# A language-model tower on one core: the square-root chain of the small attention split in two, and one DRAM fill moved in the queue

## What was changed

The chain on GpSimd is cut in two. The first part (the two additions on the variances, and a copy of the means into a tile of its own) moves to the head of the step and releases a new semaphore `d_read1`; VectorE's overwrite of `mva` waits for that one. The second part (power, products, `d_rs1`) stays where it was. The chain of the second layer norm (`par == 3`, `d_rs3`), which is not altered, now stands ahead of the `d_based` and `d_spread` work of its step. The fill of `sorted_x` is issued before the wait for `f_zeroed`, ahead of the weights.

```diff
@@ SyncE queue
+            sp.wait_ge(empty_ready, 1)
+            sp.dma_start(sorted_x.rearrange("(p c) d -> p c d", p=P),
+                         empty.unsqueeze(1).broadcast_to([P, tiles, P + 1])).then_inc(emptied, 16)
             sp.wait_ge(f_zeroed, 1)
             sp.dma_start(f1.rearrange(...)...)
...
-            sp.wait_ge(empty_ready, 1)
-            sp.dma_start(sorted_x...).then_inc(emptied, 16)
@@ GpSimd, attend(j, par)
+                if par == 0 and on(j + 4):
+                    wait(pool, d_mv1, j + 8, own=True)
+                    pool.tensor_scalar(va2[:, :, 0], mva[:, :, 1], LN_EPS, None, ALU.add)
+                    pool.tensor_scalar(va2[:, :, 1], mva[:, :, 1], 1 + LN_EPS, LN_EPS ** 2, ALU.mult, ALU.add)
+                    pool.tensor_copy(means, mva[:, :, 0])
+                    pool.drain().then_inc(d_read1, 4)
                 if par == 3 and on(j - 4):       # d_rs3 chain: was behind the two blocks below
...
                 if on(j + 2):                    # d_based
...
                 if on(j - 1):                    # d_spread
...
                 if par == 0 and on(j + 4):
                     b = at(j + 4, 4)
-                    wait(pool, d_n2, j + 4, own=True)
-                    wait(pool, d_mv1, j + 8, own=True)
-                    pool.tensor_scalar(va2[:, :, 0], mva[:, :, 1], LN_EPS, None, ALU.add)
-                    pool.tensor_scalar(va2[:, :, 1], mva[:, :, 1], 1 + LN_EPS, LN_EPS ** 2, ALU.mult, ALU.add)
-                    pool.drain()
+                    wait(pool, d_n2, j + 4)
                     pool.tensor_tensor(rs2x, va2, neg_half[:].unsqueeze(2).broadcast_to([P, 4, 2]), ALU.pow)
                     pool.drain()
-                    pool.tensor_tensor(mr2x, rs2x[:, :, 1], mva[:, :, 0], ALU.mult)
+                    pool.tensor_tensor(mr2x, rs2x[:, :, 1], means, ALU.mult)
                     pool.tensor_tensor(s12, rs2x[:, :, 0], rs2x[:, :, 1], ALU.mult)
                     pool.drain().then_inc(d_rs1, 4)
@@ VectorE, attend(j, par)
                 if on(j + 8):
                     k = par % 4
-                    wait(dve, d_rs1, j + 8 - k, own=True)
+                    wait(dve, d_read1, j + 8 - k, own=True)
                     stats(sta[:, k], mva[:, k], H[:, at(j + 8), :]).then_inc(d_mv1, 1)
```

More of the change, by code:

```diff
@@ L272, in build @@
         dw_in, d_prep_pe, d_prep_dve = sem("dw_in"), sem("d_prep_pe"), sem("d_prep_dve")
-        d_based, d_prep_pool, d_spread = sem("d_based"), sem("d_prep_pool"), sem("d_spread")
+        d_based, d_prep_pool, d_spread, d_read1 = sem("d_based"), sem("d_prep_pool"), sem("d_spread"), sem("d_read1")
         e_dve, e_pe, e_act = sem("e_dve"), sem("e_pe"), sem("e_act")
@@ L380, in build @@
         va2, rs2x = piece(8).rearrange("p (b k) -> p b k", k=2), piece(8).rearrange("p (b k) -> p b k", k=2)
-        mr2x, s12 = piece(4), piece(4)
+        mr2x, s12, means = piece(4), piece(4), piece(4)
         rsc, mrp, vc = piece(4), piece(4), piece(4)
@@ L498, in _ @@
             sp.dma_start(cproj, io["L1_attn_c_proj"].rearrange("(c p) n -> p c n", p=P)).then_inc(late_in, 16)
-            sp.wait_ge(empty_ready, 1)
-            sp.dma_start(sorted_x.rearrange("(p c) d -> p c d", p=P),
-                         empty.unsqueeze(1).broadcast_to([P, tiles, P + 1])).then_inc(emptied, 16)
             sp.wait_ge(phase_done[1], 4)
@@ L645, in attend @@
             def attend(j, par):
-                if on(j + 2):
-                    wait(pool, d_n2, j + 3, own=True)
-                    pool.tensor_tensor(scaled[:, par % 2], n2[:, par % 2], ratio[:, at(j + 2)].broadcast_to([P, P]), ALU.mult)
-                    pool.drain()
[L650 to L655, removed]
+                if par == 0 and on(j + 4):
[4 more added lines that the diff above has]
+                    pool.drain().then_inc(d_read1, 4)
                 if par == 3 and on(j - 4):
@@ L667, in attend @@
                     pool.tensor_copy(mrstd[:, b], mrp)
+                if on(j + 2):
+                    wait(pool, d_n2, j + 3, own=True)
+                    pool.tensor_tensor(scaled[:, par % 2], n2[:, par % 2], ratio[:, at(j + 2)].broadcast_to([P, P]), ALU.mult)
+                    pool.drain()
+                    pool.tensor_tensor(named[:, at(j + 2), 0:P], scaled[:, par % 2].unsqueeze(1), ctx_bias.unsqueeze(1), ALU.add).then_inc(d_based, 1)
+                if on(j - 1):
+                    wait(pool, d_rinv, j, own=True)
+                    wait(pool, d_t3, j + 2)
+                    pool.tensor_copy(rinv2[:, (par + 1) % 2].rearrange("p (h n) -> p h n", n=DK),
+                                     rinv1[:, (par + 1) % 2].unsqueeze(2).broadcast_to([P, HEADS, DK])).then_inc(d_spread, 1)
                 if on(j - 7):
```

## What the kernel has to compute

```python
h = tok(x)                                   # embedding, layer norm
h = h + attn0(layernorm(h)); h = h + ffn0(layernorm(h)); h = h + mix1(layernorm(h))
h = h + ffn1(layernorm(h))                   # ffn1, on (64, 128, 128):
    hn = ln1(x)                              # mean and variance of every token
    q, k, v = hn @ wq + bq, hn @ wk + bk, hn @ wv + bv
    attn = softmax(q @ k.T / sqrt(16))       # per head
    x = x + (attn @ v) @ wo + bo
    h2 = ln2(x)
    return x + moe(h2)                       # 8 experts, top 2, capacity
```

## Where the time went without the edit

| what | value |
|---|---|
| time, median of 2 runs | 1919.77 us (1919.14 to 1920.4) |
| time of the profiled execution | 1921.63 us, span 1919.8 us |
| busy over the span | PE 85%, VectorE 67%, ScalarE 60%, GpSimd 49% |
| small attention, 1240 to 1580 us: busy of 340 us | PE 315.37, ScalarE 280.75, VectorE 238.95, GpSimd 196.35 |
| granted TensorE clock there (1.00 is full) | 0.90 |
| 643 to 697 us, weights and fill in flight | PE busy 22.43 of 54 us, DMA share 0.95 |
| fill of `sorted_x` | 4579.5 KB, issued at 663.7 us, 35.7 us to landing |

### One profiled run, no edit

The page is one execution under the profiler, slowest core; times in us unless marked ns, Lnnn a source line. Parts: engine busy times, 40 slices in busy tenths (PEclk is TensorE's granted clock), DMA queues, the critical chain, the costliest instruction groups (busy, mean ns, idle before and its releaser), DMA issues.

```text
span 1919.8 us, 43024 instructions
## 1 busy us (share of the span) xinstructions
PE 1629.6 (85%) x10623; PEld 1355.0 (71%) x10624; DVE 1288.6 (67%) x3678; ACT 1154.5 (60%) x3810; POOL 938.6 (49%) x1709
## 2 busy tenths in 40 slices
PE   4999999999999669999999958789999992208887
PEld 2999999999999547777777745567777771208776
DVE  6888888888888766777777756577666675104443
ACT  1666666666666437777777742588777790105554
POOL 2455555555555314444444420356555551665555
PEclk8999999999999769999999979798888896559999
DMA  6000000000000460000000000000000003113330
GB/s 202 2 0 0 0 0 0 0 0 0 0 0 1 91 76 1 1 0 0 0 0 0 1 6 0 1 12 11 11 11 11 11 18 94 40 30 48 49 45 17
DMA packets 53840, 37.90 MB, mean 20 GB/s; under 512 B 10496, under 2 KB 49564, under 8 KB 53556
## 3 DMA queue, kind: packets, MB, share of 16 engines
q1 hardware_dynamic: 41508, 30.99, 6.8%
q0 software_dynamic: 12272, 6.22, 2.4%
HBM read 22.00 MB, written 17.86 MB: 21 GB/s over the span
## 4 chain that ended last, share of the span: by engine, by line
PE 59%; DVE 11%; issue 10%; DVEq 7%; ACT 4%; POOLq 4%; POOL 3%; DMA 1%; SPq 1%; ACTq 0%
PE bank L287 20%; PE bank L1556 6%; PE bank L1580 6%; PE bank L1548 6%; PE bank L1751 4%; PE bank L1588 3%; PE bank L1771 3%; DVE parts L1158 3%; ACT bank L1402 3%; POOL sorted_x L701 2%; DVEq L1325 2%; PE bank L1763 2%; DVEq L1330 1%; POOLq L687 1%; PE bank L1757 1%
## 5 line engine op out<-in xcount | busy, mean ns | idle before, releaser
L287 PE MATMUL bank<-parts 128*128 128x512 f32 x2304 | 597.3, 404 | 15.8 <-DVE parts L1158 4.2
L287 PEld LDWEIGHTS bank<-parts 128*128 128x128 f32 x2304 | 416.3, 189 | 141.9 <-DVE parts L1158 61.3
L621 POOL TENSOR_TENSOR parts<-arena,parts 128x512 fp32r<-128x512 f32 x128 | 164.6, 1286 | 223.9 <-ACT parts L1395 223.9
L1402 ACT ACTIVATE bank<-bank,vecT 128x512 f32<-128x512 f32 x256 | 169.5, 662 | 108.9 <-PE bank L287 106.7
L1363 ACT ACTIVATE arena<-bank,small 128x128 f32<-128x128 f32 x512 | 179.8, 377 | 81.0 <-DVE small L1077 81.0
L1462 ACT ACTIVATE arena<-bank,small 128x128 f32<-128x128 f32 x512 | 179.5, 385 | 5.7 <-DVE small L1269 5.7
L713 POOL DMA_INDIRECT out<-arena x71 | 110.2, 1552 | 82.6 <-DVE arena L1341 78.8
L1169 DVE TENSOR_TENSOR bank<-bank,arena 128x512 f32<-128x512 f32 x128 | 89.2, 697 | 83.7 <-ACT bank L1402 83.6
L1370 ACT ACTIVATE arena<-bank 128x512 f32<-128x512 f32 x128 | 76.5, 598 | 112.9 <-PE bank L287 108.1
L1515 ACT ACTIVATE arena<-bank,arena 128x128 f32<-128x128 f32 x284 | 81.0, 369 | 85.1 <-PE bank L1808 85.0
L1751 PE MATMUL bank<-arena 64*128 64x256 f32 x512 | 129.5, 429 | 2.7 <-ACT arena L1462 1.9
(11 more groups left out here) (369 smaller groups left out, 3609.6 us busy)
## 6 DMA issues: line engine op xcount, KB each, us to landing
sorted_x<-empty SPq DMA_DIRECT2D x1, 4579.5 KB, 35.7
arena<-sorted_x SPq DMA_DIRECT2D x71, 64.5 KB, 1.8
out<-big SPq DMA_DIRECT2D x16, 256.0 KB, 2.3
wide<-ids_rows SPq DMA_DIRECT2D x3, 896.0 KB, 10.8
big<-in_L_ffn_w SPq DMA_DIRECT2D x1, 2048.0 KB, 9.3
con<-in_constants SPq DMA_DIRECT2D x1, 1681.5 KB, 7.0
out<-arena POOLq DMA_INDIRECT x71
sorted_x<-wide,arena POOLq DMA_INDIRECT x64, 2.3
```

Of the source, the lines that this page charges most:

```text
L287: last = eng.matmul(dst, lhs[a], rhs[b], start=start and k == 0, stop=stop and k == 2)
L621: pool.tensor_tensor(hid_lo[:, c % 4], hid[:, (c // 2) % 2], hid_hi[:, c % 4].bitcast(F32), ALU.subtract).then_inc(lo_even, 1)
L1402: act.activation(ring[c % 4][:], ring[c % 4][:], ACT.Gelu, bias=fb1[:, c:c + 1]).then_inc(gelu_done, 1)
```

## On the chip

Faster: a run takes 2.5% less time than it did.

The changed kernel takes 1871.39 us (median of 2 runs, 1870.92 to 1871.87) against 1919.77 us: ratio 0.9748, 95% interval 0.9706 to 0.979, so 48.4 us less. The execution that was profiled took 1870.92 us, its span is 1869.1 us. The forecast was 1862 us in a range of 1847 to 1882 us: the range holds the time, the point is 9 us too low.

What follows compares the result with a forecast made beforehand. The prediction took TensorE as the bound. From 1919.8 us it took 55.6 us for the cycles (60.6 less 5) and 2 us for the fill, giving about 1862 us, range 1847 to 1882 us.

Steps and rivals of the forecast that it cites:

- The stop reaches the bound, TensorE: Small attention: TensorE's output product idles 1.87 us behind VectorE's stop, then takes 0.82 us where it takes 0.50 later.
- The wait and the slow clock behind it: Small attention, every four steps: VectorE's wait for GpSimd plus the lowered clock after it cost 4.66 us a cycle together.
- 13 cycles at 4.66 us: Small attention: thirteen four-step cycles each lose 4.66 us of stop cost, 60.6 us in all.
- 5 taken off: Small attention: 5 us subtracted from the 60.6 us for cycles that don't reach 4.80 us a step.
- The 23.86 us for a cycle: Small attention: four steps with a stop cost 1410.45 - 1386.59 = 23.86 us.
- The 4.80 us for a step: End of the small attention phase, no such chain left: a step costs 4.80 us, four of them 19.2 us.
- The factors arrive in time: GpSimd's second part: factors come about 3 us after the residual rows; VectorE's next normalisation needs them a little over 4 after.
- The second layer norm's wait: VectorE's wait for the second norm, 8.6 us in 13 stops, shrinks too, mostly inside the same cycles.
- The fill, 2 us: The fill leaves a stretch where TensorE waits for VectorE and ScalarE, running where DMA is idle: 2 us gained.
- The way to the other side: Rival: wait moves from overwrite to normalisation one step later, clock drops as before, time stays 1921 us; within 2% 0.11.

## Afterwards

### Why the prediction was right in direction and range, and 9 us off

**The cause of the gain.** In the small attention VectorE stopped once in four steps, 13 times for 38.8 us, because it could not overwrite the statistics until GpSimd had finished the whole square-root chain; the change lets it go on as soon as they are read. With that split alone in the kernel before, the time was 1870.4 us, the same as with the whole change (1871.4). The stop reached the engine that sets the pace, ScalarE: before the change it waited 45.3 us for VectorE in the loop of this phase, after it for no engine, and 13 cycles of four steps went from 303.4 to 254.1 us.

**"The stop reaches the bound, TensorE": the wrong engine.** The prediction read the bound from one gap, TensorE's idle 1.87 us behind VectorE. TensorE shows no gap at all after the change, yet three further products in each of its steps, about 0.8 us, left the time at 1871.5 us. Its score products count as busy while they wait for ScalarE: 2.03 us for eight that take 1.14 us when nothing holds them. ScalarE's chain of exponentials and evictions, 4.64 us busy and 0.24 us of idle time with nothing to wait for in each step, is what the step costs; that ScalarE sets the pace is read from these rows and from TensorE's spare time, for no run loaded ScalarE itself. The forecast came to no harm by the wrong engine, because it priced the stop by the length of whole cycles and not by what TensorE loses in them: the sum came near by its method, not by its mechanism. The Trainium skill, Perfetto Trace Analysis, section Identifying the Most-Contended Engine, says that the busy share of matmuls is no good measure of how near TensorE is to its limit and names the share of peak FLOPs and the busy share of weight loads instead. This trace agrees as to the measure: the weight loads are busy 184.82 of 240 us while the matmuls fill all 240. It does not bear out the page's reason, that pipelined instructions look smaller; here waiting made them look longer.

**"The wait and the slow clock behind it": both are there, the shares were not known.** The prediction took them as one term of 4.66 us a cycle. With TensorE kept busy through the stop by products of no use, the granted clock was 0.99 and not 0.90 in the stretch from 1240 to 1480 us, the output product behind every stop was at full speed, and the 13 cycles took 293.6 us. So the wait costs 293.6 - 254.1 = 39.5 us, which is 3.0 us a stop, as long as the stop itself, and the slow clock 303.4 - 293.6 = 9.8 us. Behind a stop the granted clock was 0.50 for about 5 us in the second half of the phase before the change (1.2 GHz, the lower of its two levels), and the output product's pair of instructions took 0.82 us instead of 0.50; most of that was hidden, because TensorE had the time to spare.

**13 cycles at 4.66 us: the term that was mis-sized.** 60.6 us were summed up and 5 taken off; the cycles gave 49.3. Two samples were at fault. The 23.86 us for a cycle came from the second half of the phase; the cycles before it take 21.4, 21.7, 22.9, 22.6 and 23.6 us, and the mean of the 13 is 303.4 / 13 = 23.34 us. That is 13 x 0.52 = 6.8 us too much. The 4.80 us for a step came from the end of the phase, where the steps stand unrolled behind the loop; in the loop a step takes 4.89 us, a cycle 19.55 and not 19.2 us, 4.5 us too much in all. 60.6 - 6.8 - 4.5 is 49.3 us. The 5 us taken off covered the second, not the first. So 6.3 of the 9 us by which the forecast was off are the cycles, and 2 are the fill (below); the last 1 us is less than the spread of single runs.

**The factors arrive in time: right.** The prediction held that the second part of the chain, left behind the residual rows, is done before VectorE's normalisation one step later needs it, about 3 us against a little over 4. In the changed kernel its last product ends 2.5 us after the residual rows start (1397.87 to 1400.40 us) and the normalisation starts 3.8 us after them (1401.66); it waits for GpSimd in no line of the profile. Even with the first part left in its old place and only released early, the stop shrank to 0.9 us and the time was 1875.0 us.

**The second layer norm's wait: inside the same cycles, as was supposed.** VectorE also waited 8.6 us in 13 stops for GpSimd's chain of the second norm, and the prediction gave the earlier place of that chain no gain of its own. With the split alone VectorE still waited 6.5 us for it in 15 stops, and the time was that of the whole change. Moved alone, without the split, the chain took 11 us off (1909.3 us): about 5 us of slow clock behind a stop, which makes the way to the next stop 23.6 to 23.9 us long, came behind two stops and not behind the last nine, and the other ways were about 0.3 us shorter. The split removes the stop and the slow clock with it, so the two do not add.

**The fill, 2 us: nothing.** The prediction counted 2 us for the fill of the experts' DRAM rows moving into a stretch where the DMA is idle, and gave no row for the size. Moved alone it left the time where it was (ratio 1.0004, 0.9994 to 1.0014). The weights were issued ahead of it before, and GpSimd's wait for them is 8.9 us before and 9.0 us after. Nor was the DMA quite idle in the new place: from 29.5 to 83 us its share in the kernel before was 0.25.

**The way to the other side did not happen.** The rival was that the wait moves to the normalisation and the time stays at 1921 us. VectorE waits for GpSimd nowhere in this phase's loop after the change, and neither do TensorE and ScalarE (1230 to 1540 us), so the longer head of GpSimd's step delayed nothing that another engine waits for.

The rest stays open. The stretch ahead of the attention's first output product was 3.6 us shorter in the changed kernel's trace and the part behind the 13 cycles 2.2 us longer; with the split alone that product starts at 1238.07 us, as before the change (1238.40), and the total is the same, so neither belongs to the mechanism. Why the first cycles of the phase were cheaper was not tried, nor why much the same idle time of TensorE is followed by spells of the lower clock of different length.

### What to carry to other kernels

A buffer that one engine reads and another overwrites should be released by its last read, not by the end of the chain that starts with that read; here the two lie 2 us apart, and releasing at the first of them, once every four steps, gave 44 of the 49 us. To price such a stop, follow it to the engine that never waits once it is gone, and compare whole stretches, with the first cycles in them, with a step from the same loop: one cycle and one step from elsewhere gave 60.6 us for 49.3. When an engine looks fully busy, a few instructions of no use on it test whether it sets the pace: if the time stays, it had room.

### What the runs showed of the hardware that was not expected

- Much the same idle time of TensorE was followed by very different spells of the lower clock. In the kernel before, idle 1.87 us led to a granted clock of 0.50 from 1295 to 1297 us (the stop at 1293.64) and, later in the phase, from 1386.60 to 1391.90 us; with the second norm's chain moved alone, idle 1.74 us led to none from 1316.70 to 1339 us (1.00), and idle 1.73 us to 0.51 from 1383.80 to 1387.30. Seven products put into each stop kept the granted clock at 0.99 from 1240 to 1480 us.
- Products at the lower clock cost little where TensorE had time to spare: 9.8 us of the 49.3. The stop at 1383.80 us, with 3.5 us at the lower clock behind it, was followed by the next stop after 22.36 us, no later than one in a stretch without any (22.37).
- A step of the same work takes 4.89 us inside the loop and 4.82 in the unrolled steps behind it. ScalarE sits idle for "issue" in front of one eviction in each step, 0.24 us in the loop and 0.18 us behind it, in the changed kernel:

```profile
1391.77 0.38 ACT L1487 ACTIVATE arena<-bank 128x256 f32<-128x256 f32 x1 [0.24 <-issue]
...
1503.98 0.38 ACT L1487 ACTIVATE arena<-bank 128x256 f32<-128x256 f32 x1 [0.18 <-issue]
```
